# Weight splits ahead of the feed-forward loops, later down-weight load, and a biased exponential head by head

### What is the reference?

```python
x = x + attn(cond(x, cond_64))
# second attention (16 heads of 64, one shared key/value head, 33 keys)
q, k = l2norm(q) * q_scale, l2norm(k) * k_scale
sim = einsum('bhid,bjd->bhij', q, k) * 8 + attn_bias   # masked
out = ln(softmax(sim) @ v @ Wout, g_out)
# feed-forward: 8 experts, top 2, two loops
for _ in range(2):
    z_norm = rmsnorm(z, norm_w)
    cw = topk_weights(softmax(z_norm @ router_w))
    for e in range(8):
        mixed += cw[:, e] * ((silu(z_norm @ w1[e]) * (z_norm @ w3[e])) @ w2[e])
    z = z + mixed
return x + z
```

### What does the change do?

It moves every `split_lo` out of the feed-forward loop: 1 and 2 go into gaps of the key path of the second attention, 3 where 1 was, 4 just before the last value copy, 5 to 7 between attention and loop. The `split_hi` copies move ahead to match. The exponential of the first half of heads is no longer one ScalarE instruction of 128x264 after a VectorE subtraction, but eight of 128x33 with the negated maximum as bias; the subtraction of that half is gone. VectorE's order in the softmax changes: both totals now come behind all second-half steps up to the subtraction, and the first transpose behind both reciprocals. The loads of w13 for experts 6 and 7 wait for `kv_mm`, the load of w2 waits for the first `pT_c`; gates is issued ahead of rel_in. The constant matmuls before the values go from 13 to 17.

```diff
--- before.py
+++ after.py
@@ -50,7 +50,7 @@
 GU_BANKS = 3, 4, 5, 6, 7, 1, 3, 4
 HT_BANKS = 2, 5, 2, 5, 6
 
-WARM = {"start": 7, "gates": 6, "ups": 0, "yT": 0, "kj": 1, "b_prob": 2, "oT_b": 1, "xgT": 1, "pT_c": 13, "pT_c2": 4, "z0": 1}
+WARM = {"start": 7, "gates": 6, "ups": 0, "yT": 0, "kj": 1, "b_prob": 2, "oT_b": 1, "xgT": 1, "pT_c": 17, "pT_c2": 4, "z0": 1}
 
 
 def offsets(parts):
@@ -254,8 +254,8 @@
         @block.sync
         def _(sp):
             sp.dma_start(early_sb[:], early).then_inc(d["early"], 16)
+            sp.dma_start(gates_sb[:], gates).then_inc(d["gates"], 16)
             sp.dma_start(rel_in_sb[:], rel_in).then_inc(d["rel_in"], 16)
-            sp.dma_start(gates_sb[:], gates).then_inc(d["gates"], 16)
             sp.dma_start(ups_sb[:], ups).then_inc(d["ups"], 16)
             sp.dma_start(downs_sb[:].rearrange("p u n -> p (u n)"), downs).then_inc(d["downs"], 16)
             sp.dma_start(qkv_sb[:], qkv).then_inc(d["qkv"], 16)
@@ -268,7 +268,10 @@
             for e in range(E):
                 if e == 1:
                     sp.dma_start(wq_sb[:].rearrange("p c n -> p (c n)"), w_q).then_inc(d["wq"], 16)
+                if e == 6:
+                    sp.wait_ge(s["kv_mm"], 1)
                 sp.dma_start(w13_sb[:, e, :], w13[:, e, :]).then_inc(d_w13[e], 16)
+            sp.wait_ge(s["pT_c"], 1)
             sp.dma_start(w2_sb[:].rearrange("p e f n -> p (e f n)"), w2).then_inc(d["w2"], 16)
             sp.wait_ge(s["result"], 1)
             sp.dma_start(out, result[:]).then_inc(d["out"], 16)
@@ -652,10 +655,12 @@
             act.wait_ge(s["rel_pre"], 2)
             act.activation(rel_a[:], rel_b[:], ACT.Tanh).then_inc(s["rel_tanh"], 1)
 
+            split_hi(1)
             act.wait_ge(s["xcT_mm"], 1)
             copy(xgT[:], ps[:, 0, 0:P], scale=main_at("g_norm")).then_inc(s["xgT"], 1)
             act.wait_ge(s["xc_mm"], 1)
             act.activation(sq_x[:], ps[:, 3, 0:D], ACT.Square, accum_out=ss_x[:]).then_inc(s["xc_read"], 1)
+            split_hi(2)
             act.wait_ge(s["kv_mm"], 1)
             act.activation(sq_k[:], ps[:, 4, 0:CD], ACT.Square, accum_out=ssk[:]).then_inc(s["ssk"], 1)
 
@@ -664,25 +669,24 @@
             act.wait_ge(s["qc_mm"], 1)
             act.activation(sq_q[:, 0:4, :].rearrange("p c t -> p (c t)"), ps[:, 5, :], ACT.Square).then_inc(s["sq_q_low"], 1)
             copy(qT[:, 0:4, :].rearrange("p c t -> p (c t)"), ps[:, 5, :]).then_inc(s["qT"], 1)
-            split_hi(1)
+            split_hi(3)
             act.wait_ge(s["qc_mm"], 2)
             act.activation(sq_q[:, 4:8, :].rearrange("p c t -> p (c t)"), ps[:, 6, :], ACT.Square).then_inc(s["sq_q_high"], 1)
             copy(qT[:, 4:8, :].rearrange("p c t -> p (c t)"), ps[:, 6, :]).then_inc(s["qT_high"], 1)
 
-            split_hi(2)
-            split_hi(3)
-            for i, v in enumerate(HEAD_HALVES):
-                act.wait_ge(s["c_sub"], i + 1)
-                act.activation(c_prob[:, v], c_prob[:, v], ACT.Exp).then_inc(s["c_exp"], 1)
-                if i == 0:
-                    split_hi(4)
+            split_hi(4)
             split_hi(5)
+            split_hi(6)
+            act.wait_ge(s["c_max"], 1)
+            for h in range(CH // 2):
+                ins = act.activation(c_prob[:, h], c_prob[:, h], ACT.Exp, bias=c_max[:, h:h + 1])
+            ins.then_inc(s["c_exp"], 1)
+            act.wait_ge(s["c_sub"], 1)
+            act.activation(c_prob[:, HEAD_HALVES[1]], c_prob[:, HEAD_HALVES[1]], ACT.Exp).then_inc(s["c_exp"], 1)
+            split_hi(7)
             for n in range(3):
                 act.wait_ge(s["oc_mm"], n + 1)
                 act.activation(*values_c(n), ACT.Identity, bias=main_at("null_v")).then_inc(s["oT"], 1)
-                if n == 1:
-                    split_hi(6)
-                    split_hi(7)
 
 
             def hidden_copy(l, j):
@@ -933,9 +937,11 @@
             dve.wait_ge(s["xc_read"], 1)
             dve.tensor_scalar(floor[:], ss_x[:], NORM_FLOOR / D, NORM_FLOOR * LN_EPS, ALU.mult, ALU.add).then_inc(s["floor"], 1)
             dve.tensor_scalar(var_x[:], ss_x[:], 1.0 / D, LN_EPS, ALU.mult, ALU.add).then_inc(s["var_x"], 1)
+            split_lo(1)
             dve.wait_ge(s["floor"], 1)
             dve.wait_ge(s["ssk"], 1)
             dve.tensor_scalar(rk_in[:], ssk[:], floor[:], None, ALU.max).then_inc(s["rk_in"], 1)
+            split_lo(2)
             dve.wait_ge(s["rk"], 1)
             dve.tensor_scalar(kd[:], ps[:, 4, 0:CD].unsqueeze(1).broadcast_to([P, 2, CD]), rk[:], None,
                               ALU.mult).then_inc(s["kd"], 1)
@@ -972,11 +978,11 @@
             def greatest(i):
                 v = HEAD_HALVES[i]
                 dve.wait_ge(s["c_biased"], i + 1)
-                dve.tensor_reduce(c_max[:, v], c_prob[:, v], AX.X, ALU.max).then_inc(s["c_max"], 1)
-
-            def less_greatest(i):
-                v = HEAD_HALVES[i]
-                dve.wait_ge(s["c_max"], i + 1)
+                dve.tensor_reduce(c_max[:, v], c_prob[:, v], AX.X, ALU.max, negate=(i == 0)).then_inc(s["c_max"], 1)
+
+            def less_greatest():
+                v = HEAD_HALVES[1]
+                dve.wait_ge(s["c_max"], 2)
                 dve.tensor_tensor(c_prob[:, v], c_prob[:, v], keys_of(c_max[:, v]), ALU.subtract).then_inc(s["c_sub"], 1)
 
             def total(i):
@@ -1000,7 +1006,7 @@
                 dve.wait_ge(s[("c_norm", "c_norm_high")[i]], 1)
                 dve.transpose(pT_c[:, v], c_prob[:, v, 0:SEQ]).then_inc(s["pT_c"], 1)
 
-            split_lo(1)
+            split_lo(3)
             dve.wait_ge(s["bias_mm"], 1)
             dve.wait_ge(s["key_bias"], 1)
             dve.tensor_tensor(bias[:, :, 0:SEQ], ps[:, 1, :].rearrange("p (k h) -> p h k", h=CH),
@@ -1009,29 +1015,29 @@
             scale(0)
             add_bias(0)
             greatest(0)
-            less_greatest(0)
 
             scale(1)
             dve.wait_ge(s["rstd"], 1)
             dve.scalar_tensor_tensor(v_c[:], ps[:, 4, CD:2 * CD], rstd[:], row("null_v_row"), ALU.mult,
                                      ALU.subtract).then_inc(s["v_c"], 1)
+            add_bias(1)
+            greatest(1)
+            less_greatest()
             total(0)
-            add_bias(1)
             one_over_total(0)
-            greatest(1)
-            less_greatest(1)
-            turn(0)
             total(1)
             one_over_total(1)
+            turn(0)
 
             normalise()
             turn(1)
             dve.wait_ge(s["xb_mm"], 1)
             dve.wait_ge(s["x_b"], 1)
             dve.tensor_tensor(xb[:], ps[:, 1, 0:D], x_b[:], ALU.add).then_inc(s["xb"], 1)
+            split_lo(4)
             dve.wait_ge(s["oc_mm"], 4)
             dve.tensor_scalar(*values_c(3), main_at("null_v"), None, ALU.add).then_inc(s["oT"], 1)
-            for e in range(2, 6):
+            for e in range(5, 8):
                 split_lo(e)
 
             for l in range(LOOPS):
@@ -1069,8 +1075,6 @@
                     gate_rows(e + 1)
                     if e == 0:
                         dve.wait_ge(s["rt_w"], 2 + l)
-                    if l == 0 and e in (0, 2):
-                        split_lo(6 + e // 2)
                     hidden_rows(e)
                     hidden_rows(e + 1)
```

### Where does the old version spend its time?

One profiled execution on the slowest core, in us unless ns is written; L12 is line 12 of the kernel. 1 busy time (PEld: TensorE's weight loads), 2 busy tenths in 40 slices (PEclk: granted clock), 3 DMA queues, 4 the chain that ended last, 5 costly groups with the idle time before them and its releaser, 6 DMA issues.

```text
span 66.1 us, 1684 instructions; the slowest of 8 cores (64.0 to 66.1 us)
## 1 busy us (share of the span) xinstructions
PE 58.7 (89%) x654; PEld 44.7 (68%) x654; DVE 42.3 (64%) x133; ACT 31.5 (48%) x83; POOL 14.2 (21%) x34
## 2 busy tenths in 40 slices
PE   4999999999989992099999989988999799999950
PEld 1365978687658892093344967855999688889940
DVE  0028382489976376058985987999962179999210
ACT  5201501358673789003259364776632547794300
POOL 4000000463570354059550007000000040000000
PEclk9999999999999999995599999999999999999999
DMA  0699999998999941000000000000000000000001
GB/s 0 94 248 263 243 272 283 294 170 172 326 343 375 403 204 45 20 10 0 0 0 0 10 0 0 5 0 0 0 0 0 0 10 0 0 0 0 0 0 40
DMA packets 3181, 6.33 MB, mean 96 GB/s; under 512 B 483, under 2 KB 1379, under 8 KB 3046
## 3 DMA queue, kind: packets, MB, share of 16 engines
q1 hardware_dynamic: 3174, 6.23, 32.4%
HBM read 6.17 MB, written 0.07 MB: 94 GB/s over the span
## 4 chain that ended last, share of the span: by engine, by line
PE 73%; DVE 15%; issue 6%; ACT 1%; DVEq 0%; ACTq 0%
PE ps L282 17%; PE ps L538 11%; PE ps L503 5%; PE ps L522 3%; PE ps L506 3%; PE ps L473 3%; PE ps L509 3%; PE ps L437 3%; DVE a_f L1056 2%; PE ps L323 2%; PE ps L315 2%; DVE w_lo L810 2%; PE ps L295 2%; DVE b_sum L911 2%; PE ps L384 2%
## 5 line engine op out<-in xcount | busy, mean ns | idle before, releaser
L282 PE MATMUL ps<-const-bfloat16-1.0 128*128 128x512 bf16 x36 | 12.9, 499 | 0.8 <-PEq L1142 0.8
L698 ACT ACTIVATE tanh_f<-ps,st_half_t 128x256 f32<-128x256 f32 x16 | 7.2, 471 | 2.5 <-PE ps L509 2.4
L282 PEld LDWEIGHTS ps<-const-bfloat16-1.0 128*128 128x128 bf16 x36 | 4.2, 122 | 6.2 <-issue 5.1
L503 PE MATMUL ps<-w_hi,nT_hi 128*128 128x512 f32 x16 | 6.8, 427 | 1.1 <-ACT nT_hi L610 0.7
L1061 DVE SCALAR_TENSOR_TENSOR h_f<-ps,rt_w,a_f 128x256 f32<-128x256 f32 x16 | 6.9, 473 | 0.0
L506 PE MATMUL ps<-w_lo,nT_hi 128*128 128x512 f32 x16 | 6.5, 404 | 0.0
L509 PE MATMUL ps<-w_hi,nT_lo 128*128 128x512 f32 x16 | 6.0, 392 | 0.0
L1056 DVE SCALAR_TENSOR_TENSOR a_f<-tanh_f,ps 128x256 f32<-128x256 f32 x16 | 5.9, 410 | 0.0
L610 ACT ACTIVATE hT_f<-ps 128x512 f32<-128x512 f32 (+1 forms) x8 | 4.4, 545 | 2.9 <-PE ps L522 1.9
L810 DVE TENSOR_TENSOR w_lo<-w_sb,w_hi 128x512 fp32r<-128x512 f32 x8 | 5.2, 684 | 0.0
L503 PEld LDWEIGHTS ps<-w_hi,nT_hi 128*128 128x128 f32 x16 | 3.0, 188 | 2.7 <-ACT nT_hi L610 1.3
(11 more groups left out here) (204 smaller groups left out, 115.3 us busy)
## 6 DMA issues: line engine op xcount, KB each, us to landing
w_sb<-in_w SPq DMA_DIRECT2D x8, 256.0 KB, 10.3
w_sb<-in_w SPq DMA_DIRECT2D x1, 1024.0 KB, 12.9
woutT_sb<-in_w_outT SPq DMA_DIRECT2D x1, 512.0 KB, 8.4
wq_sb<-in_w_q SPq DMA_DIRECT2D x1, 512.0 KB, 10.4
gates_sb<-in_gates SPq DMA_DIRECT2D x1, 320.0 KB, 3.6
ups_sb<-in_ups SPq DMA_DIRECT2D x1, 320.0 KB, 5.0
downs_sb<-in_downs SPq DMA_DIRECT2D x1, 320.0 KB, 5.9
rows_sb<-in_rows SPq DMA_DIRECT2D x1, 200.0 KB, 8.6
```

Source lines behind the costliest of these rows:

```text
L282: pe.matmul(ps[:, bank, :], ones[:, 0:P], ones, start=True, stop=True)
L503: pe.matmul(ps[:, GU_BANKS[e], :], nT_hi[:], w13_hi[:, e, :], start=True, stop=False)
L698: act.activation(tanh_f[:, e, :], ps[:, GU_BANKS[e], 0:F], ACT.Tanh, scale=st[l]["half_t"][:]).then_inc(s["tanh_f"], 1)
```

### How long did it take before?

| core | span, us | idle time of TensorE within the second query_squares (L396), us |
|---|---|---|
| 0 | 65.3 | 1.37 |
| 3 | 65.7 | 2.09 |
| 6 | 66.0 | 2.26 |

### Faster or slower?

Run time went down by 4.2%.

The kernel after the change takes 64.96 us (median of 12; 64.44 to 65.17) against 67.78 us before (median of 12; 67.36 to 68.46). The ratio is 0.958, 95% interval 0.955 to 0.962: 2.82 us faster. The forecast was 66.4 us, 65.2 to 67.5, so the direction was right and the gain was about twice what was forecast. The runs of this study were made on more than one chip; each experiment is told with the kernel before as it ran on the same chip. An execution that ran over 1.5% above the fastest of its kernel, or with one half of the cores over 1% longer at a lower clock, is left out of the ratios, though not of the medians.

A forecast was written before the change was run, and what follows sets the result against it. Three things were taken to set the end: VectorE's chain in the first feed-forward loop, TensorE's gap in the query matmuls, and the softmax. 67.84 - 0.9 - 1.0 + 0.5 = 66.4 us, range 65.2 to 67.5.

The forecast's parts named there:

- The gap of TensorE: Small query matmuls ahead of the softmax: idle 2.83 us on core 7, 0.33 on core 5; forecast gain 1.0 us.
- Late code as the reading of the gap: Query matmuls ahead of the softmax: TensorE's idle time read as code arriving late while loads fill the DMA engines.
- The feed-forward loop: First feed-forward loop: making all low halves earlier leaves it bound by TensorE, gaining 0.9 of 1.03 us.
- The softmax: Second attention's softmax: one 0.43 us pass goes, first transpose starts about 0.8 us later; charged 0.5 us.
- The moved splits in the key path: Key path of the second attention: the moved splits fall into idle time of both engines; 0 us.
- The four further constant matmuls: Ahead of the first values: the added matmuls fall into the wait for the transpose; 0 us.

### Why was the prediction wrong in its size?

The forecast was 67.84 - 0.9 - 1.0 + 0.5 = 66.4 us; measured were 64.96 us, 0.24 us under the low end of the range. The main cause of the gain is that the load of the 1024 KB of down weights and those of the last two 256 KB tiles of gate and up weights now wait, and TensorE no longer stands idle inside its small matmuls on the query squares. Put alone into the kernel before, the two waits on the load queue moved the start of the final addition of the mean core from 63.09 to 61.04 us; the whole change moved it to 60.61. Taken out of the kernel after, they left it at 67.14 us, 0.997 of the kernel before on the same chip.

- **The gap of TensorE: the mis-sized term.** The prediction gave the slowest core 1.0 us, about half of the 2.1 us by which the span of the worst core (idle for 2.83 us there) exceeds that of the best (0.33), on the thought that the two held-back tiles would now meet the code. They did not: the 16 KB packet of the instruction queue q8 came at 20.5 to 22.1 us instead of 23.6 to 25.7, before their data arrived, and no core had any gap left. The stretch from the input of the second attention to the first maximum of its softmax became 1.73 us shorter in the mean of the cores, 2.84 us on the slowest (9.68 us on core 7 before, 6.84 on core 5 after). The waits, not the moved splits, did it: they alone gave 1.89 us of the mean in this stretch. On the slowest cores the sum of what was measured is: start 0.44 us later, this stretch 2.84 shorter, softmax to the end of attention 0.50 longer, first loop 0.90 and second 0.03 shorter, together 2.83 us; of these the gap lies by far the furthest from its term, and the 0.44 us are within the scatter of the cores at the start. The gain is not the same on every chip: where the kernel before took 66.28 us, the change with the order of gates and rel_in put back gained only 1.0 us; whether the gap was shorter there is not shown.
- **Late code as the reading of the gap: right as far as the runs can tell.** The profile names no cause. But the gap ended 2.3 to 2.7 us behind the start of a packet of queue q8 on all fifteen cores that had one in the two profiles with early loads, and that packet came at the end of the burst of loads. With 1536 KB sent together from 22 us on, the next such packet slid from about 26 to 29 us, and up to 230 GB/s arriving during the same matmuls made no gap. On four cores of three kernels the packet before it came as late as 19.1 to 20.1 us, and there TensorE stood still ahead of an earlier matmul for 0.17 to 1.26 us, until 2.2 to 2.5 us behind that packet. Two of these kernels held w2 back, so this does not remove every such wait. What holds the packet back is not shown. The Trainium skill, Runtime: NRT & Kernel Launch, section Instruction fetch mechanics, says that each sequencer fetches its next 16 KiB block of code through a DMA queue of its own while it executes the one at hand. The packets of 16 KB agree with that. The same section of the Trainium skill calls the cost of crossing a block mostly hidden; here the trace decides otherwise, as up to 2.83 us were not.
- **The feed-forward loop: right.** 0.9 us were forecast for taking two low halves out of the first loop; it went from 13.29 to 12.36 us in the mean of the cores, 0.93.
- **The softmax: right.** 0.5 us were forecast as its cost. Behind the first maximum the first transpose came 1.0 us later (0.8 was forecast) and the second only 0.1; the stretch from maximum to the end of attention took 8.82 us instead of 8.27. With the old softmax put back into the kernel after it took 8.34. So this part of the change costs 0.48 us, and the kernel would be faster without it.
- **The moved splits in the key path: 0.17 us, not 0.** From the input of the second attention to the second half of the query squares the kernel before with only the loads late takes 5.59 us, the whole change 5.76. The low half of expert 2 now runs on VectorE while GpSimd computes the scale of the keys (`rk`), and the scaled keys (`kd`) start 2.87 instead of 2.49 us behind that input; part of that is absorbed later.
- **The four further constant matmuls: taken as 0, and worth about 1.5 us on each core that they protect.** With 13 instead of 17 in the kernel after TensorE stood idle for 2.18 us ahead of the first values instead of 1.31, and on 14 of 24 core spans its clock fell to the lower level for 3.4 us. From the first maximum to the end of attention such a core took 10.35 us, a core without it in the same execution 8.83; and as every execution had at least four such cores, the slowest core was one each time. That kernel took 66.62 us on a chip where the kernel before took 68.39; the kernel after was not timed there, so the 1.5 us come from its trace and not from a difference of times. The forecast counted the matmuls only by whether they delay the values, which they do not, and missed that the later transpose made the idle time longer.
- **The start: 0.38 us sooner up to the second attention, not forecast and not explained.** With only the loads late it was 0.24 us sooner. All of the 0.38 lies ahead of the first matmul on gates, which starts at 6.26 instead of 6.71 us. The cores of one execution differ here by up to 1.3 us, and the run with the order of the two first loads put back, at 6.40 us, did not settle it.

Where GpSimd computes `rk`, the timeline of the kernel after on core 5:

```profile
22.62 0.92 POOL L778 TENSOR_TENSOR rk<-rk_in,main_sb 128x1 f32<-128x1 f32 x1 [2.39 <-DVE rk_in L943]
```

and of the kernel before on core 3:

```profile
22.61 0.55 POOL L774 TENSOR_TENSOR rk<-rk_in,main_sb 128x1 f32<-128x1 f32 x1 [2.39 <-DVE rk_in L938]
```

The operation is the same and starts at the same time, but takes 0.37 us longer while VectorE subtracts two SBUF tiles. It is so on every core profiled: 0.55 us on the 40 of the five kernels in which VectorE does nothing meanwhile, 0.92 or 0.93 us on the 40 of the five with the subtraction there. The Trainium skill, GPSIMD Engine Reference, section Specifications, says that GpSimd shares its SBUF interfaces with VectorE and contends with VectorE instructions that have two SBUF inputs; the two rows agree. No run varied this alone.

The first values and the second, with the new softmax: the timeline of TensorE and ScalarE, kernel after, core 5.

```profile
32.98 0.84 ACT L689 ACTIVATE oT<-ps,main_sb 128x256 f32<-128x256 f32 x2 [1.44 <-PE ps L467]
...
33.87 0.48 PE L467 MATMUL ps<-pT_c,v_c 32*64 32x128 f32 x16
```

The second transpose is done at 33.18 us, but the second values start at 33.87, behind the copies of the first values (32.98 to 33.82 us). That is 0.69 us behind the transpose; with the old softmax it is 0.14 us, and most of the 0.48 us lies there.

### What carries over to other kernels?

An idle stretch of a sequencer put down to "issue", at the same instruction on every core but of a different length, asks for a look at when the packets of the instruction queues land: a large load that nobody needs yet can stand ahead of them, and a wait on the load queue costs nothing if the data still come in time. Work moved off one engine's chain must be followed to what it makes wait; here one subtraction of 0.43 us less came with a transpose 1.0 us later and cost 0.48 us. A filler matmul is to be judged by the idle time it leaves and by the granted clock behind it, not only by whether it delays the next real one. And a gain measured on one chip need not come out on another: compare kernels on one chip, or stage by stage.

### What did the runs show of the hardware?

- With the program's loads queued without a break until about 25 us, the second 16 KB packet of instruction queue q8 started at 23.6 to 25.7 us; with a first burst of loads that ended at 18.9 to 21.5 us, at 20.5 to 22.1 us (kernel after). Where TensorE stood still for 0.17 us or more inside the matmuls on the query squares or ahead of the one on `rel_c`, it resumed 2.2 to 2.7 us behind the start of the packet, in all 19 cases, and the wait cost up to 2.83 us of a core.
- Up to 230 GB/s of arriving data did not slow the matmuls that ran meanwhile: 0.44 us for 31 of them, as in the kernel after.
- A TensorE idle for 2.18 us, between constant matmuls and the first values, fell to the lower clock on 14 of 24 core spans, for 3.4 us; after 1.31 us idle at the same place it did on none of 96. The length of that one idle time does not decide alone: with the old softmax, 13 constant matmuls and late loads it was 1.24 us, with 0.29 us more ahead of the second values, and one core of eight fell in each of two profiled executions.
- A 128x1 power on GpSimd took 0.92 us beside a VectorE subtraction of two SBUF tiles, and 0.55 us without.
